# Attention inner product and adapter down projection of a four-stage kernel, merged per sequence

## The chip, the cores and the metric

The kernel runs on one core of one Trainium2 chip. The metric is the device time of one execution in microseconds (us), taken as the median over repeated executions; the kernel before has a median of 876.14 us over 3 runs (875.79 to 876.61).

## The reference, cut to what matters

32 sequences of 128 tokens by 512 features pass through four residual stages. The change touches the first two.

```python
x = x + L0(x)       # attention-like pooling
x = x + L1(x)       # adapter with a profile chosen per sequence, then layer norm
x = x + L2(x)       # stencil over rows and columns plus a reaction term
x = x + L3(x)       # MLP 512 -> 2048 -> 512, gelu, 128 of the outputs from an expert per sequence
# L0:
attn_in = tanh(einsum('bsd,da->bsa', x, W1) + b1)          # the inner product, 512 -> 128
scores  = einsum('bsa,a->bs', attn_in, v)
p       = softmax(where(mask, scores[:, None, :], -1e30))  # mask by prompt type, 3 kinds
pooled  = einsum('bjl,bld->bjd', p, x) / cnt
# L1 (hidden = x + pooled):
z = relu(einsum('bsh,bhk->bsk', hidden, down_w[id]) + down_b[id])   # the down projection, 512 -> 128
y = hidden + einsum('bsk,bkh->bsh', z, up_w[id]) + up_b[id]
```

The kernel computes the down projection on x itself first (u = x·Wd) and mixes u with the softmax weights (identity included) afterwards.

## The kernel before, in words

Sequences go in 16 pairs. A step p runs the MLP (L3) of pair p and, between its parts, the first three stages ("the front") of pair s = p + 1. A step has 16 slots, t = 0 to 15, one for each block of 128 hidden features. Steps 0 and 1 are written out, steps 2 to 13 are a hardware loop, steps 14 and 15 are written out again. There is no scheduler: each engine has its own program, in the order of the code, and semaphores join them. What stands where in a slot comes from the tables `STEADY` (L31) and `LOADS` (L33).

**TensorE (PE), a slot.** `mlp_in(p, t)` (L1080 to L1100): 12 matmuls into `h_ps`, each weight split in a high and a low part (fp32r), three products. Then the front's piece of the slot (`front_piece`). Then `mlp_out(p, t-1)` (L1102 to L1138): 4 matmuls with `h_hi` (L1131) and 2 with `h_lo` (L1136). So `mlp_out` of block t needs `h_hi` one slot after `mlp_in` of it.

**What makes h_hi and h_lo.** In slots 0 to 3, ScalarE (ACT) does one Gelu (L573) and VectorE (DVE) copies `h_hi` (L829) and subtracts `h_lo` (L831). From slot 4 ACT does two Gelus (L571 gives `h_hi`, L573 the full value) and DVE only L831.

**The front before, from pair 3 on.** Slot 0: the inner product of both sequences of the pair, 12 matmuls with the 128 x 128 blocks of W1 as the weights and 256 tokens moving (L1275). ACT: tanh with bias (L580). DVE: penalties of the mask, 6 operations (L844, L852). Slot 1: one fp32 matmul with `vrep` (v repeated over columns) gives the scores of both sequences over all partitions (L1154); DVE adds and takes the maximum (L864, L868); ACT takes the exponentials of both sequences (L589), then splits x of sequence 0 (L596), whose low part is a DVE operation (L803). Slot 2: DVE makes the softmax weights (L883 to L889); PE projects sequence 0 in fp32 (L1164). Slot 3: x of sequence 1 is split. Slots 4 and 6: the weights are turned (L1170). Slots 5 and 7: mixing and pooling (L1175, L1192 to L1196); in slot 5 the projection of sequence 1 (L1164).
**GpSimd (POOL)** adds the residual bases in slot 2 (L525, L526), four operations which wait until the stores of the last pair's output have landed (`stored`), because they write the buffer that is stored.

**SyncE (SP)** issues all DMAs in order. At the start of a step it reads six indices from SBUF. Slot 1: the two stores and one pair of expert loads. Slot 3: another pair of expert loads (which wait for PE, `out_done`), then the down weights of sequence 1. Slot 6: the down weights of the next pair's sequence 0. The up weights go to `uw_sb` in slots 6 and 9.

Of the kernel before, what the change touches and what calls it, by code (L numbers as in the profile page):

```python
# [5 lines left out]
F32 = mybir.dt.float32  # L6
# [7 lines left out]
P = 128  # L14
# [18 lines left out]
LOADS = dict(down=(3, 6), lnb=(6, 9), up=(6, 9), ub=(8, 10), gain=(9, 11), shift=(9, 11), xT=7, x=14)  # L33
# [19 lines left out]
MASK_OPS, LAP_OPS = 8, 12  # L53
VREP_OPS, TAB_OPS = 10, 20
# [22 lines left out]
def build(nc, x, xT, ids, kept_src, once_src, l0_w1, dw, uw, ub, lng, lnb,  # L77
          w1, w2, b2, we, be, out):
    with ExitStack() as ctx:
# [13 lines left out]
        shapes = dict(w1=[P, DC, HID], w2e=[P, HC, W2C], l0_w1=[P, DC, P])  # L93
        with ExitStack() as loaded:
            w1_raw, w2e_raw, l0_w1_raw = (loaded.enter_context(nc.sbuf_tensor(f"{n}_raw", shape, F32))
                                                  for n, shape in shapes.items())
        w1_lo, w2e_lo, l0_w1_lo = (sb(f"{n}_lo", shape, F32R) for n, shape in shapes.items())
        w1_hi, w2e_hi, l0_w1_hi = (sb(f"{n}_hi", shapes[n], F32R) for n in ("w1", "w2e", "l0_w1"))
# [18 lines left out]
        xT_hi, xT_lo = (a[:, :].rearrange("p (c n) -> p c n", c=DC) for a in scratch)  # L117
# [7 lines left out]
        dw_sb = sb("dw_sb", [P, DC, P])  # L125
        uw_sb = sb("uw_sb", [P, D])

        def adapter(k):

            spare = res[:, 0, :].rearrange("p (c n) -> p c n", c=DC)  # L130
            if isinstance(k, int) and k in (1, 3):
                return spare, (res[:, 1, :] if k == 1 else uw_sb[:, :])
            return dw_sb[:, :, :], uw_sb[:, :]
# [44 lines left out]
        half = sb("half", [P, 1])  # L178
        unread = sb("unread", [P, 1])
        nmax = sb("nmax", [P, 2])  # L180
        esum = sb("esum", [P, 2])
        den = sb("den", [P, 2])
        rden = sb("rden", [P, 2])
        stats = sb("stats", [P, 2, 6])
        mv = sb("mv", [P, 2, 2])
        vpe = sb("vpe", [P, 2])
        rstd = sb("rstd", [P, 2])
# [49 lines left out]
        zT_done, z_made, up_done = sem("zT_done"), sem("z_made"), sem("up_done")  # L237
        xT_hi_made, xT_lo_made = sem("xT_hi_made"), sem("xT_lo_made")
# [19 lines left out]
        def _(sp):  # L258
# [25 lines left out]
            def load_down(e, j, k):  # L284
                sp.dma_start(adapter(k)[0], dw[bass.ds(e, 1)].rearrange("a (c p) n -> p (a c) n", p=P)).then_inc(dw_in[j], 16)

            def load_up(e, j, k):
                sp.dma_start(adapter(k)[1], uw[bass.ds(e, 1)].rearrange("a p n -> p (a n)")).then_inc(uw_in[j], 16)
# [48 lines left out]
            def load_front(t, s, j, e, at):  # L337

                k = 2 * s + j
                if t == LOADS["down"][at]:  # L340
                    sp.wait_ge(u_done, k)
                    load_down(e, j, k)
                load_rest(t, s, j, e, at)

            def load_rest(t, s, j, e, at):
# [4 lines left out]
                if t == LOADS["up"][at]:  # L350
                    if isinstance(s, int) and s + j <= SPLIT_FROM:
                        sp.wait_ge(up_done, k)
                    else:
                        sp.wait_ge(wide_lo_made[1 - j], 2 * (s + j - SPLIT_FROM))
                    load_up(e, j, k)
# [7 lines left out]
            def opening():  # L363
# [4 lines left out]
                sp.dma_start(kept[:, :], kept_src).then_inc(kept_in, 16)  # L368
# [29 lines left out]
                sp.wait_ge(up_done, 1)  # L398
# [12 lines left out]
            def step(p, front):  # L411
# [5 lines left out]
                if front:  # L417
                    es_next = [index(1, 2 * s + j) for j in range(2)]
                    e1 = index(0, 2 * s + 1)
                if more:  # L420
                    e2 = index(0, 2 * s + 2)
                for t in range(HC):
# [40 lines left out]
        def _(pool):  # L463
# [7 lines left out]
            def masks():  # L471
                fill(ident[:, :], 0.0)
                fill(after[:, :], 0.0)
                fill(before[:, :], 0.0)
                fill(half[:, :], -0.5)
                fill(lap, 0.0)
                pool.memset(ones_row, 1.0).then_inc(ones_set, 1)
                pool.wait_ge(masks_made, 5)
                mark(ident[:, :], 1.0, 0, 1, -1, ALU.not_equal)
                mark(after[:, :], 1.0, 0, 1, -1, ALU.is_ge)  # L480
                mark(before[:, :], 1.0, 0, -1, 1, ALU.is_ge)
                mark(lap, 1.0, -1, 1, -1, ALU.not_equal)
# [67 lines left out]
        def _(act):  # L550
# [40 lines left out]

            def split_x(s, j):
# [20 lines left out]
            def split_up(s, j):  # L613
# [3 lines left out]
                act.copy(wide_hi[j], adapter(2 * s + j)[1]).then_inc(wide_hi_made[j], 1)  # L617
# [26 lines left out]
            def split_xT(s):  # L644

                act.wait_ge(x3_made, 2 * s)
                act.wait_ge(xT_in, 16 * s)
                act.copy(xT_hi, xT_v).then_inc(xT_hi_made, 1)

            def opening():  # L650
# [6 lines left out]
                act.wait_ge(masks_made, 4)  # L657
                act.activation(rden[:, 0:1], half[:, :], ACT.Tanh)
# [20 lines left out]
                act.activation(unread[:, :], half[:, :], ACT.Gelu)  # L679
# [8 lines left out]
            def step(p, front):  # L688
                s = p + 1
                more = front and not (isinstance(s, int) and s == NPAIR - 1)  # L690
                first = isinstance(p, int) and p == 0
                for t in range(HC):
                    hidden(p, t)
                    if isinstance(p, int) and p == SPLIT_HID_FROM - 2 and t == SPLIT_L0_AT:
                        act.copy(l0_w1_hi[:, :, :], l0_w1_raw[:, :, :]).then_inc(l0_hi_made, 1)
                    if front and not first and t == 0:
# [682 lines left out]
```

## Time and profile before

| | |
|---|---|
| median of 3 runs | 876.14 us |
| profiled execution: its own time | 874.66 us |
| profiled execution: span of the trace | 872.8 us |
| granted TensorE clock in all 40 slices | 9 tenths or more of full speed |
| PE busy | 866.5 us, 99% |
| DVE, ACT, POOL busy | 71%, 53%, 13% |
| pair period in the loop (400.73 to 453.84 us) | 53.11 us |
| DMA | 126.21 MB, mean 145 GB/s |

The span is what the trace covers of the program; 1.9 us lie around it in the profiled execution. Matmuls are pipelined: a row's duration runs longer than the distance from its start to the next row's start, so what a group costs PE is read from starts.

### The profile page before, as it was taken

What the parts mean: (1) busy time and instruction counts of PE and PEld (TensorE: products, weight loads), DVE (VectorE), ACT (ScalarE), POOL (GpSimd) and SP (SyncE); (2) the same over time, 40 slices, a digit from 0 to 9 for tenths busy, and PEclk for the clock granted to TensorE, in tenths of its full rate; (3) what the DMA queues carried; (4) which work ended last, traced back from release to release, by engine and by line L of the source; (5) the groups of instructions that cost most, each with busy time, mean ns of one, the idle gap of its engine ahead of it and who ended that gap; (6) DMA issues with size and microseconds to landing.
All of it is one profiled execution on the core that took longest, in us unless ns stands there. A gap on an engine that the chain in (4) does not pass through costs nothing.

```text
span 872.8 us, 18906 instructions
## 1 busy us (share of the span) xinstructions
PE 866.5 (99%) x5524; PEld 780.3 (89%) x5524; DVE 621.3 (71%) x1299; ACT 464.2 (53%) x990; POOL 112.6 (13%) x161
## 2 busy tenths in 40 slices
PE   9999999999999999999999999999999999999998
PEld 6888999999899999999999999999999999998997
DVE  6889577776867868687685777768778686776721
ACT  2865546455555654646555465555555546455432
POOL 4030111110111100111001111001111001110100
PEclk9999999999999999999999999999999999999999
DMA  8985453644636345363544536445363453633300
GB/s 283 332 280 169 120 153 115 171 132 126 161 108 198 103 139 157 115 191 103 148 145 128 161 113 167 135 126 150 112 198 101 140 164 111 186 107 109 100 2 24
DMA packets 145512, 126.21 MB, mean 145 GB/s; under 512 B 12552, under 2 KB 113544, under 8 KB 145486
## 3 DMA queue, kind: packets, MB, share of 16 engines
q1 hardware_dynamic: 144798, 125.61, 48.0%
q10 hardware_dynamic: 688, 0.30, 0.1%
q8 instruction: 11, 0.18, 0.1%
q14 instruction: 15, 0.12, 0.0%
HBM read 101.75 MB, written 8.39 MB: 126 GB/s over the span
## 4 chain that ended last, share of the span: by engine, by line
PE 98%; DVE 1%; ACT 0%; issue 0%; DVEq 0%; ACTq 0%
PE h_ps L1098 42%; PE acc L1131 27%; PE acc L1136 13%; PE turn L1164 3%; PE sc L1275 2%; PE sc L1154 1%; PE wide L1184 1%; PE sc L1175 1%; PE wide L1192 1%; PE turn L1192 1%; PE wide L1194 1%; PE turn L1194 1%; PE turn L1196 1%; PE wide L1196 1%; PE turn L1184 1%; PE small L1217 1%
## 5 line engine op out<-in xcount | busy, mean ns | idle before, releaser
L571 ACT ACTIVATE h_hi<-h_ps,kept 128x256 fp32r<-128x256 f32 x196 | 93.4, 476 | 293.7 <-PE h_ps L1098 293.7
L831 DVE TENSOR_TENSOR h_lo<-h_ps,h_hi 128x256 fp32r<-128x256 f32 x256 | 108.0, 422 | 173.7 <-ACT h_ps L573 171.7
L1131 PE MATMUL acc<-w2e_hi,h_hi 128*128 128x512 f32 x510 | 211.8, 415 | 0.0
L1131 PE MATMUL acc<-w2e_lo,h_hi 128*128 128x512 f32 x510 | 201.1, 394 | 0.0
L1098 PEld LDWEIGHTS h_ps<-x3T_hi,w_hi 128*128 128x128 f32 x1024 | 155.7, 189 | 19.9
L1098 PE MATMUL h_ps<-x3T_hi,w_lo 128*128 128x256 f32 x1024 | 164.5, 283 | 0.0
L1098 PE MATMUL h_ps<-x3T_lo,w_hi 128*128 128x256 f32 x1024 | 164.5, 283 | 0.0
L1098 PE MATMUL h_ps<-x3T_hi,w_hi 128*128 128x256 f32 x1024 | 163.1, 282 | 0.0
L1136 PE MATMUL acc<-w2e_hi,h_lo 128*128 128x512 f32 x510 | 158.4, 391 | 0.0
L573 ACT ACTIVATE h_ps<-h_ps,kept 128x256 f32<-128x256 f32 x256 | 114.7, 448 | 54.6 <-PE h_ps L1098 48.1
L1098 PEld LDWEIGHTS h_ps<-x3T_lo,w_hi 128*128 128x128 f32 x1024 | 141.0, 191 | 0.0
L1098 PEld LDWEIGHTS h_ps<-x3T_hi,w_lo 128*128 128x128 f32 x1024 | 140.7, 191 | 0.1
L1136 PEld LDWEIGHTS acc<-w2e_hi,h_lo 128*128 128x128 f32 x510 | 95.6, 188 | 22.6 <-DVE h_lo L831 0.6
L798 DVE TENSOR_TENSOR w2e_lo<-w2e_raw,w2e_hi 128x512 fp32r<-128x512 f32 x120 | 106.0, 884 | 6.3 <-ACT w2e_hi L563 6.2
L1131 PEld LDWEIGHTS acc<-w2e_lo,h_hi 128*128 128x128 f32 x510 | 96.6, 189 | 13.8 <-issue 0.7
L1131 PEld LDWEIGHTS acc<-w2e_hi,h_hi 128*128 128x128 f32 x510 | 96.4, 189 | 13.2 <-issue 0.7
L525 POOL TENSOR_TENSOR res<-x,b_sb 128x384 f32<-128x384 f32 x32 | 33.4, 1044 | 323.1 <-DMA out_x<-res 303.9
L563 ACT CAST w2e_hi<-w2e_raw 128x512 fp32r<-128x512 f32 x120 | 74.4, 621 | 0.0
L510 POOL TENSOR_TENSOR rstd<-vpe,half 128x1 f32<-128x1 f32 x32 | 18.8, 588 | 309.4 <-DVE vpe L921 309.4
L514 POOL TENSOR_TENSOR ya<-xt 128x510 f32<-128x510 f32 x31 | 32.2, 1037 | 82.8 <-DVE xt L935 82.8
L803 DVE TENSOR_TENSOR scratch<-xt,scratch 128x512 fp32r<-128x512 f32 x28 | 27.9, 998 | 20.4 <-ACT scratch L596 20.4
L829 DVE CAST h_hi<-h_ps 128x256 fp32r<-128x256 f32 x60 | 25.2, 420 | 10.2 <-ACT h_ps L573 10.2
(197 smaller groups left out, 1013.6 us busy)
## 6 DMA issues: line engine op xcount, KB each, us to landing
w2e_raw<-in_we SPq DMA_DIRECT2D x256, 128.0 KB, 2.2
scratch<-xt SPq DMA_DIRECT2D x60, 224.0 KB, 3.5
xt<-in_x SPq DMA_DIRECT2D x16, 512.0 KB, 3.6
out_x<-res SPq DMA_DIRECT2D x32, 256.0 KB, 2.1
lnb_sb<-in_lnb SPq DMA_DIRECT2D x31, 256.0 KB, 4.3
uw_sb<-in_uw SPq DMA_DIRECT2D x31, 256.0 KB, 4.6
lng_sb<-in_lng SPq DMA_DIRECT2D x31, 256.0 KB, 4.2
dw_sb<-in_dw SPq DMA_DIRECT2D x30, 256.0 KB, 3.5
```

The costliest lines, as they stand in the source:

```text
L514: pool.tensor_tensor(ya[:, j, 1:D - 1], xt[:, j, 0:D - 2], xt[:, j, 2:D], ALU.add).then_inc(nb_made, 1)
L525: pool.tensor_tensor(res[:, j, 0:SH], x3[:, j, 0:SH], b2_sb[:, :], ALU.add).then_inc(res_made, 1)
L563: act.copy(experts_of(w2e_hi, c), experts_of(w2e_raw, c)).then_inc(e_hi_made, 1)
L571: act.activation(h_hi[:, t % 2, :], h_slot(t), ACT.Gelu, bias=b1_sb[:, t:t + 1]).then_inc(hi_by_act, 1)
L573: act.activation(h_slot(t), h_slot(t), ACT.Gelu, bias=b1_sb[:, t:t + 1]).then_inc(gelu_made, 1)
L798: dve.tensor_tensor(experts_of(w2e_lo, c), experts_of(w2e_raw, c), experts_of(w2e_hi, c).bitcast(F32), ALU.subtract).then_inc(e_lo_made, 1)
L803: dve.tensor_tensor(wide_lo[j], source, wide_hi[j].bitcast(F32), ALU.subtract).then_inc(wide_lo_made[j], 1)
L831: dve.tensor_tensor(h_lo[:, t % 2, :], h_slot(t), h_hi[:, t % 2, :].bitcast(F32), ALU.subtract).then_inc(h_lo_made, 1)
L1098: last = pe.matmul(h_slot(t), w[:, c, t * P:(t + 1) * P], v[:, c, :], start=(c == 0 and i == 0), stop=(c == DC - 1 and i == 2))
L1131: pe.matmul(acc[j][:, :], h_hi[:, t % 2, j * P:(j + 1) * P], w[:, t, cols], start=(t == 0 and i == 0), stop=False)
L1136: last = pe.matmul(acc[j][:, :], h_lo[:, t % 2, j * P:(j + 1) * P], w2e_hi[:, t, cols], start=False, stop=(t == HC - 1))
L1164: last = pe.matmul(dst, xT_of(s)[:, c, j * P:(j + 1) * P], adapter(2 * s + j)[0][:, c, :], start=(c == 0), stop=(c == DC - 1))
```

## The change

From pair 3 on (13 of the 16 pairs) the inner product and the down projection become one group of 12 matmuls per sequence. W1 and the sequence's down weights lie side by side in `both_hi`, `both_lo` (names `l_dw_hi`, `l_dw_lo` in the rows); the tokens of one sequence are the weights of the matmul and the 256 columns of both matrices move. Tokens are now on the partitions, so that b1 is added by DVE from a broadcast row, tanh has no bias, and the product with v is a DVE multiply and a DVE reduce into one column; PE turns that column, broadcast, into the score row (`late_score`). All of this goes by sequence: sequence 0 in slots 0 to 2, sequence 1 in slots 3 to 5. The down weights are split in high and low parts, by ACT and DVE: those of sequence 0 in slot 14 of the step before, those of sequence 1 in slot 1; sequence 1's are the first load of a step. x of sequence 0 is split in slot 2, not 1, that of sequence 1 in slot 4, not 3. The up weights go to `ya` and are loaded in slots 1 and 3. The masks need 4 operations for each pair instead of 6.

```diff
-LOADS = dict(down=(3, 6), lnb=(6, 9), up=(6, 9), ub=(8, 10), gain=(9, 11), shift=(9, 11), xT=7, x=14)
+
+LATE = dict(inner=(0, 3), scores=(1, 4), soft=(2, 5), split_x=(2, 4), down=1, down_next=14)
+LOADS = dict(down=(3, 6), lnb=(6, 9), up=(1, 3), ub=(8, 10), gain=(9, 11), shift=(9, 11), xT=7, x=14)
...
-                if t == LOADS["down"][at]:
+                if t == (0 if at == 0 and not (isinstance(s, int) and s < SPLIT_HID_FROM) else LOADS["down"][at]):
                     sp.wait_ge(u_done, k)
                     load_down(e, j, k)
...
+            def split_down(s, j):
+                act.wait_ge(dw_in[j], 16 * (s + 1))
+                act.copy(dw_hi, dw_sb).then_inc(dw_hi_made, 1)
+
+            def keep_projected(s, j):
+                act.wait_ge(u_done, 2 * s + j + 1)
+                act.wait_ge(zT_done, 2 * s)
+                act.copy(th_of(j), sc[:, 0, P:2 * P]).then_inc(u_copied, 1)
+
+            def inner_tanh(s, j):
+                act.wait_ge(biased_made, 2 * (s - SPLIT_HID_FROM) + j + 1)
+                act.activation(sc[:, 0, 0:P], sc[:, 0, 0:P], ACT.Tanh).then_inc(tanh_made, 1)
...
+            def add_inner_bias(s, j):
+
+                dve.wait_ge(u_copied, 2 * s + j + 1)
+                dve.wait_ge(rows_in, 32)
+                dve.tensor_tensor(sc[:, 0, 0:P], sc[:, 0, 0:P], b1_row[:, :], ALU.add).then_inc(biased_made, 1)
+
+            def weigh(s, j):
+                n = 2 * (s - SPLIT_HID_FROM) + j + 1
+                dve.wait_ge(tanh_made, n)
+                dve.tensor_tensor(sc[:, 0, 0:P], sc[:, 0, 0:P], vrep[:, :], ALU.mult).then_inc(weighed_made, 1)
+                dve.wait_ge(weighed_made, n)
+                dve.wait_ge(sc_done, 2 * s - 3 + j)
+                dve.tensor_reduce(score_of[:, j:j + 1], sc[:, 0, 0:P], AX.X, ALU.add).then_inc(summed_made, 1)
...
+            def inner_and_project(s, j):
...
+                for c in range(DC):
+                    for i, (v, w) in enumerate(((xT_hi, both_hi), (xT_hi, both_lo), (xT_lo, both_hi))):
+                        last = pe.matmul(sc[:, 0, :], v[j][:, c, :], w[:, c, :], start=(c == 0 and i == 0),
+                                         stop=(c == DC - 1 and i == 2))
+                last.then_inc(u_done, 1)
+
+            def late_score(s, j):
+
+                pe.wait_ge(summed_made, 2 * (s - SPLIT_HID_FROM) + j + 1)
+                pe.wait_ge(u_copied, 2 * s + j + 1)
+                pe.transpose(sc[:, 1, j * P:(j + 1) * P], score_of[:, j:j + 1].to_broadcast([P, P]),
+                             ident[:, :]).then_inc(sc_done, 1)
...
+                if late and t == LATE["scores"][1]:
+                    late_score(s, 1)
...
+                    if front and t == LATE["scores"][0] and not (isinstance(s, int) and s < SPLIT_HID_FROM):
+                        late_score(s, 0)
```

On PE, in slot 4 of a loop step, this stood before (L1098 is `mlp_in`, L1170 turns the weights of sequence 0, L1131 and L1136 are `mlp_out` of block 3):

```order
L1098 MATMUL h_ps<-x3T_hi,w_hi 128x256 x4
L1098 MATMUL h_ps<-x3T_hi,w_lo 128x256 x4
L1098 MATMUL h_ps<-x3T_lo,w_hi 128x256 x4
L74 REGISTER_ALU
L1169 REGISTER_ALU
L1170 MATMUL small<-ident,prob 128x128
L1110 REGISTER_ALU
L1131 MATMUL acc<-w2e_hi,h_hi 128x512
```

And now (L1193 is `mlp_in`, L1376 `late_score` of sequence 1, L1226 `mlp_out`):

```order
L1193 MATMUL h_ps<-x3T_hi,w_hi 128x256 x4
L1193 MATMUL h_ps<-x3T_hi,w_lo 128x256 x4
L1193 MATMUL h_ps<-x3T_lo,w_hi 128x256 x4
L1375 REGISTER_ALU
L1376 MATMUL sc<-ident,few 128x128
L76 REGISTER_ALU
L1265 MATMUL small<-ident,prob 128x128
L1205 REGISTER_ALU
L1226 MATMUL acc<-w2e_hi,h_hi 128x512
```

PE has a new matmul here that waits for the sum of sequence 1 (`summed_made`), and everything after it stands behind it.

On DVE, this stood before from slot 1 to the end of the softmax weights in slot 2 (L803 is the low part of x of sequence 0, L829 and L831 make `h_hi` and `h_lo` of block 2, L883 to L889 the softmax weights; the low part of the expert weights, L798, and block 3's `h_hi` and `h_lo` come next):

```order
L803 TENSOR_TENSOR scratch<-xt,scratch 128x512
L825 REGISTER_ALU
L829 CAST h_hi<-h_ps 128x256
L830 REGISTER_ALU
L831 TENSOR_TENSOR h_lo<-h_ps,h_hi 128x256
L882 REGISTER_ALU
L883 REGISTER_ALU
L883 TENSOR_TENSOR den<-esum,cnt 128x2
L884 REGISTER_ALU
L886 RECIPROCAL rden<-den 128x2
L889 SCALAR_TENSOR_TENSOR prob<-prob,rden,ident 128x128 x2
```

And now, from the end of the softmax weights of sequence 0 in slot 2 to the sum of sequence 1 in slot 3 (L843 is the low part of x, L838 that of the expert weights; L869, L871 make block 3's `h_hi`, `h_lo`; L883, L888, L891 are bias, product with v and sum):

```order
L842 ISA
L843 TENSOR_TENSOR scratch<-xt,scratch 128x512
L837 REGISTER_ALU
L838 TENSOR_TENSOR w2e_lo<-w2e_raw,w2e_hi 128x2x2x128
L865 REGISTER_ALU
L869 CAST h_hi<-h_ps 128x256
L870 REGISTER_ALU
L871 TENSOR_TENSOR h_lo<-h_ps,h_hi 128x256
L881 REGISTER_ALU
L883 TENSOR_TENSOR sc<-sc,b_row 128x128
L888 TENSOR_TENSOR sc<-sc,vrep 128x128
L891 TENSOR_REDUCE few<-sc 128x1
```

The split of x went from ahead of block 2's `h_hi` to behind the softmax weights, and the sum of sequence 1 stands behind all of it.

On ACT, this is slots 1 to 3 now (L615 exponential, L602 high part of the down weights, L581 Gelu, L622 high part of x, L607 copy of u, L611 tanh):

```order
L615 ACT_TABLE_LOAD
L615 ACTIVATE prob,kept<-prob,kept 128x128
L601 ISA
L602 CAST l_dw_hi<-l_dw_raw 128x4x128
L575 REGISTER_ALU
L581 ACT_TABLE_LOAD
L581 ACTIVATE h_ps<-h_ps,kept 128x256
L621 REGISTER_ALU
L622 CAST scratch<-xt 128x512
L571 CAST w2e_hi<-w2e_raw 128x2x2x128
```

Before, both exponentials and the high part of x stood where one exponential and the down weights stand now; a second visit to Exp with its two table loads is new in slots 4 and 5.

## Rows read from the trace of the kernel before

**Rows 1.** First part of the page: busy us, share of the span, instructions.

```profile
PE 866.5 (99%) x5524; PEld 780.3 (89%) x5524; DVE 621.3 (71%) x1299; ACT 464.2 (53%) x990; POOL 112.6 (13%) x161
```

**Rows 2.** Timeline of PE, a loop pair's slots 0 to 4: start, us, operation.

```profile
400.73 0.46 PE L1275 MATMUL sc<-scratch,l_w_hi 128*128 128x256 f32 x2
...
402.21 0.64 PE L1098 MATMUL h_ps<-x3T_hi,w_hi 128*128 128x256 f32 x4
...
405.47 0.63 PE L1098 MATMUL h_ps<-x3T_hi,w_hi 128*128 128x256 f32 x4
...
406.89 1.06 PE L1164 MATMUL turn<-dw_sb,xT_raw 128*128 128x128 f32 x8
...
409.17 0.65 PE L1098 MATMUL h_ps<-x3T_hi,w_hi 128*128 128x256 f32 x4
...
410.61 0.40 PE L1131 MATMUL acc<-w2e_hi,h_hi 128*128 128x512 f32 x1
...
412.00 0.64 PE L1098 MATMUL h_ps<-x3T_hi,w_hi 128*128 128x256 f32 x4
...
413.44 0.27 PE L1170 MATMUL small<-ident,prob 128*128 128x128 f32 x1
...
414.93 0.64 PE L1098 MATMUL h_ps<-x3T_hi,w_hi 128*128 128x256 f32 x4
```

**Rows 3.** Timeline of ACT, same pair, end of slot 1 to slot 2.

```profile
406.49 0.40 ACT L589 ACTIVATE prob<-prob,nmax 128x128 f32<-128x128 f32 x1 [0.89 <-DVE nmax L868]
...
407.28 0.60 ACT L596 CAST scratch<-xt 128x512 fp32r<-128x512 f32 x1
407.90 1.28 ACT L573 ACT_TABLE_LOAD   x1
409.19 0.45 ACT L573 ACTIVATE h_ps<-h_ps,kept 128x256 f32<-128x256 f32 x1
```

**Rows 4.** Timeline of DVE, same pair, slots 1 to 3.

```profile
406.03 0.42 DVE L868 TENSOR_REDUCE nmax<-prob 128x2 f32<-128x256 f32 x1
...
409.68 0.42 DVE L829 CAST h_hi<-h_ps 128x256 fp32r<-128x256 f32 x1 [0.39 <-ACT h_ps L573]
...
410.86 0.61 DVE L889 SCALAR_TENSOR_TENSOR prob<-prob,rden,ident 128x128 f32<-128x128 f32 x2
411.39 0.68 DVE L798 TENSOR_TENSOR w2e_lo<-w2e_raw,w2e_hi 128x512 fp32r<-128x512 f32 x1
411.99 0.42 DVE L829 CAST h_hi<-h_ps 128x256 fp32r<-128x256 f32 x1
...
412.79 0.68 DVE L803 TENSOR_TENSOR scratch<-xt,scratch 128x512 fp32r<-128x512 f32 x1
```

**Rows 5.** Groups by line and form, DVE then ACT: busy us, mean ns of one.

```profile
L807 DVE TENSOR_TENSOR side_lo<-sc,side_hi 128x128 fp32r<-128x128 f32 x28 | 7.9, 281 | 0.0
...
L623 ACT ACTIVATE sc<-sc,kept 128x128 f32<-128x128 f32 x28 | 9.5, 338 | 0.8
```

**Rows 6.** Line L803 alone: duration of one, ns, min/median/max.

```profile
L803 DVE TENSOR_TENSOR scratch<-xt,scratch x28: 679/688/1424, 88.7 to 784.5; 128x512 fp32r<-128x512 f32 x28
L803 DVE TENSOR_TENSOR scratch<-uw_sb,scratch x28: 679/682/683, 100.0 to 800.0; 128x512 fp32r<-128x512 f32 x28
```

**Rows 7.** Timeline of POOL, same pair: first and last residual operation.

```profile
406.35 1.00 POOL L525 TENSOR_TENSOR res<-x,b_sb 128x384 f32<-128x384 f32 x1 [20.61 <-DMA out_x<-res]
...
408.70 0.91 POOL L526 TENSOR_TENSOR res<-x,be_sb 128x128 f32<-128x128 f32 x1
```

**Rows 8.** Timeline of SP's DMA issues, end of a step and start of the next.

```profile
397.57 0.93 SPq L322 DMA_DIRECT2D w2e_raw<-in_we  x2
403.28 1.00 SPq L335 DMA_DIRECT2D out_x<-res  x2
```

**Rows 9.** Tile dw_sb: time from issue to landing.

```profile
DMA to landing us min/median/max: 2.7/3.5/5.9
```

**Rows 10.** Timeline of DVE at the end of a step, before slot 0 of the next.

```profile
451.90 0.69 DVE L967 TENSOR_TENSOR x3T_lo<-wide,x3T_hi 128x512 fp32r<-128x512 f32 x1 [0.47 <-ACT x3T_hi L642]
```

More of the change, by code:

```diff
@@ L432, in step @@
                         load_expert_bias(es_next, s)
+                    if isinstance(p, int) and p == SPLIT_HID_FROM - 2 and t == 4:
+                        sp.wait_ge(sc_done, SPLIT_HID_FROM)
+                        for i, row in enumerate((b1_row, vrep)):
+                            sp.dma_start(row[:, :], l0_rows[i:i + 1, :].rearrange("a n -> (a n)").partition_broadcast(P)).then_inc(rows_in, 16)
                     if front and not first:
                         load_front(t, s, 1, e1, 0)
+                    for j in range(2 if front else 0):
+                        if t == LOADS["up"][j] and not (first and j == 0):
+                            sp.wait_ge(x3_made, 2 * s)
+                            load_up(e1 if j else e0, j, 2 * s + j)
                     if first:
@@ L677, in opening @@
                 exponentials(1)
-                act.activation(unread[:, :], half[:, :], ACT.Gelu)
+                act.activation(unread, half, ACT.Gelu)
                 split_turned(0, 0)
@@ L724, in step @@
                             split_experts_hi(p + ahead, c)
+                    if more and not first and t == LATE["down_next"]:
+                        split_down(s + 1, 0)
                 if front:
@@ L1014, in step @@
                 first = isinstance(p, int) and p == 0
+                late = not (isinstance(s, int) and s < SPLIT_HID_FROM)
                 for t in range(HC):
@@ L1017, in step @@
                         add_residual(p - 1)
+                    if front and late and t == LATE["soft"][1]:
+                        late_soft(s, 1)
                     if isinstance(p, int) and p == SPLIT_HID_FROM - 2 and t == SPLIT_L0_AT:
@@ L1031, in step @@
                         k = 2 * s + j
-                        if t == STEADY["split_x"][j] and not first:
+                        if t == (LATE if late else STEADY)["split_x"][j] and not first:
                             split_wide_lo(xt[:, j, :], j, 2 * (s - SPLIT_FROM) + 1)
@@ L1266, in front_piece @@
                     pe.wait_ge(z_made, 2 * s)
                     need(pe, side_lo_made[1], 2 * (s - SPLIT_FROM))
[L1268 removed]
+                    if late:
+                        inner_and_project(s, 0)
+                    else:
                         plain_hid(s)
[L1270 to L1277 removed]
```

234 lines of the change are left out of this document (140 added, 94 removed).

## The prediction

> **What bounds the kernel now.** I read the page first: TensorE is busy for 99% of the span, no other engine for more than 71% [rows 1]. The timeline of PE shows how: one group starts where the one before lets it, with no wait in a loop pair. So two things can move the time: what PE has to do, and whether PE must wait. I price PE's work from start to start [rows 2]. The inner product costs 1.48 us (400.73 to 402.21). A `mlp_in` costs 1.44 (412.00 to 413.44), a `mlp_out` 1.39 (410.61 to 412.00). From 402.21 to 405.47 stand `mlp_in`, the score matmul and `mlp_out`: the score costs 3.26 - 1.44 - 1.39 = 0.43. A projection with one `mlp_out` takes 2.28 (406.89 to 409.17): 0.89 by itself. A transposition with one `mlp_out` takes 1.49 (413.44 to 414.93): 0.10. Then come ACT and DVE in the same slots, since PE's feed runs through them: the Gelu of block 2 starts only at 409.19, behind two exponentials, a split and a table load [rows 3], although its `mlp_in` ended near 406.9 [rows 2].
>
> **PE's work, before and after.** Out of each of the 13 pairs go the inner product 1.48, the score 0.43 and two projections at 0.89: 3.69 us. In come two groups of 12 matmuls with 256 moving columns, the shape and number of the old inner product, 2 x 1.48, and two transpositions at 0.10: 3.16 us. PE saves 0.53 us for each pair, 6.9 us in all, if it still never waits.
>
> **Sequence 0 fits.** The new order puts PE at `late_score` of sequence 0 at 400.73 + 1.48 + 1.44 + 1.39 = 405.04. DVE has its bias, product and sum ready near 404.7 by my count of its operations at the distances of this pair, two mask operations fewer. Margin 0.3. The low part of the down weights added in slot 14 (0.60, as L798 in 411.39 to 411.99 [rows 4]) goes ahead of an idle 0.47 [rows 10]; about 0.15 reaches slot 0.
>
> **Sequence 1 does not.** On the path now: PE reaches its `late_score` after, from 405.04, a transposition 0.10, `mlp_in` 2, `mlp_out` 1, `mlp_in` 3, the merged group 1.48, `mlp_out` 2, `mlp_in` 4: 405.04 + 0.10 + 3 x 1.44 + 2 x 1.39 + 1.48 = 413.72. What must be ready by then goes through ACT and DVE, in this order:
>
> Start of the Gelu of block 2. DVE's maximum ended at 406.45 before (406.03 + 0.42 [rows 4]). Now the bias, product and sum stand ahead of it, two mask operations don't, and add and maximum are of half width: about 0.2 later, so the exponential starts near 406.7. Two exponentials took 0.79 (406.49 to 407.28), one takes 0.40: 407.1. The down weights must have landed too. SP reads one index more: six and the loop's turn took at most 403.28 - 398.50 = 4.8 us [rows 8], so one is below 0.8; with 0.4 their issue is near 403.7, and with the median of 3.5 to landing [rows 9] they are there at 407.2. Both meet. Then the split 0.62 and the table load 1.29 [rows 3]: the Gelu starts at about 409.1, against 409.19 before. So far nothing is lost.
>
> From this Gelu to the sum. Before, Gelu to L798 took 411.39 - 409.19 = 2.20. One of two softmax-weight operations goes (0.61 for two, about 0.26 for the second): 1.94. Now L803 stands here, 0.60 at the distance of a 128 x 512 operation, where it used to run before this Gelu, while DVE waited. Then L798 0.60 and `h_hi`, `h_lo` of block 3 0.80 (411.99 to 412.79) [rows 4]. Sum 3.94: DVE comes to the bias of sequence 1 at 413.0, when PE has had the group ready for 2 us. Then, each waiting for the last: bias 0.28, tanh on ACT 0.34, product 0.28, sum 0.28 [rows 5], with some 0.04 for each of three handovers: 414.3. PE must load its weights after that: with its semaphore 0.19 (the L1170 transposition's own record is 0.27, of which 0.10 is its distance). PE starts at 414.5, not at 413.72: a wait of 0.78 us, larger than what was saved.
>
> **POOL.** The residual operations start when the stores have landed, 406.35, and end at 408.70 + 0.91 = 409.61 [rows 7]. The stores now stand behind a seventh index and the down weights, about 1.0 later. So POOL works from 407.4 to 410.6 or longer. L803 on x took 688 ns in half of its runs and up to 1424 in others, the same line on `uw_sb` 679 to 683 [rows 6], and in this pair it overlapped POOL. It now runs at 411.0, at POOL's end; the new low part of the down weights (two operands in SBUF, like L803) runs at 407.8, in the middle, with 1.0 us of margin to PE's group at 409.41. Ends: nothing, or 0.74 for L803 and as much for L798 behind it, 1.5 together. I take 0.2, nearer the lower end, because they only brush.
>
> The Trainium skill, "SBUF — State Buffer", section on the shared port, says that a VectorE instruction with two SBUF inputs contends with a GpSimd instruction that reads SBUF, and that the loser blocks for the whole instruction. By that rule, the trace's two populations of L803 are blocked and free runs; it speaks against this change, and if L803 met a whole POOL operation every time, the loss would be at the upper end.
>
> **The sum.** 13 x (0.78 + 0.2 - 0.53) = 13 x 0.45 = +5.9 us. The profiled execution took 874.66 us (span 872.8, 1.9 around it), which gives 880.6; the median of the runs is 1.5 above the profiled one, so 882.0. The opening's fewer mask operations and the moved up weights are costed at nothing: the first run beside DMAs that DVE waits for anyway, the second are issued slots before their use; if that cover fails, the opening pays once, not 13 times.
>
> **Slots 4 to 7.** The second visit to Exp: after block 4's two Gelus (`mlp_in` 4 ends near 413.9, so they end near 414.9), load 1.28, exponential and copies 1.1, x and expert splits 1.2, load 1.29: block 5's first Gelu ends near 419.9; `mlp_out` 5 comes near 421.3 by the prices of [rows 2] (414.5, two transpositions 0.2, two `mlp_out` 2.8, two `mlp_in` 2.9, the pooling of slot 5 about 0.8, and a transposition). Covered by some 1.4 us; without that cover each us costs 13.
>
> The Trainium skill, "ScalarE: Activation LUTs", section "What ACT_TABLE_LOAD costs", gives 1283 ns for the load plus about 1380 ns of drain for each switch. This trace agrees with the load and not with the drain: 407.90 + 1.28 = 409.18, and the Gelu starts at 409.19 [rows 3]. By the page, slots 4 and 5 would need 2.8 more than I counted.
>
> **The rivals.**
>
> *No wait, faster.* The chain to sequence 1's sum is 0.8 us or more shorter: handovers overlap, or the Gelu of block 2 starts earlier since two exponentials became one. Then the 6.9 stay: 869.2. It decides at a wait of 0.53. For it: the Gelu chain is built from many small distances. Against: 3.94 of them are the distances of this very pair. A chance of 0.17 for a wait below 0.38, with all or part of the gain.
>
> *A wash.* Wait between 0.38 and 0.65: within 0.2% (1.75 us, about what a measurement of this kernel can tell from no change): 0.15.
>
> *The down weights are late.* ACT stands in order behind `dw_in`. With the longest landing, 5.9 [rows 9], instead of 3.5, the Gelu of block 2 is 2.4 later, and the wait grows by as much: 13 x 2.4 = 31 us, 913. Against: only the queue's first transfers of a step are near it. Also here: ACT crowded in slot 5, by a drain of 2.8 less 1.4 of cover, 1.4 x 13 = +18, 900; the trace speaks against it. Together 0.08.
>
> *The change doesn't do what it says*, if the merged group ran slower than 1.48: for each 0.1 of it, 26 groups give 2.6 us. Nothing in the shape speaks for it.
>
> **How the numbers follow.** Forecast 0.60, with its own range: wait 0.65 (below the worked 0.78, no POOL) to 1.5 (POOL's half of the upper end): 13 x 0.12 = +1.6 to 13 x 0.97 = +12.6, that is 878 to 889. The low rival 0.17, the wash 0.15, the late ones 0.08. For 8 in 10 the range leaves out the full gain (below 872) and the long tails above 890. Faster 0.17, same 0.15, slower 0.68.
>
> **What would show it.** PE idle or its weight load idle before `late_score`, waiting for DVE L891, 0.8 to 1.0 us, 13 times, all for sequence 1, none for sequence 0. PE's groups at 1.48 and 0.10. DVE: L843 behind L908, partly stretched by POOL. ACT: block 2's Gelu about where it was. The prediction is wrong if PE's row shows no wait at `late_score`, if the wait stands in another slot (block 2's or 5's `mlp_out`, the merged group), or if ACT idles ahead of L602 for a DMA.

## The result and the profile after

| | before | after |
|---|---|---|
| median (4 runs each) | 875.96 us (874.62 to 876.61) | 886.98 us (886.92 to 888.23) |
| profiled execution, its span | 872.8 us | 885.1 us |
| mean period of a loop pair | 53.12 us | 54.01 us |

The ratio is 1.0131, 95% interval 1.0114 to 1.0149: the change costs 11.0 us, where 5.9 were forecast. The time lies inside the range. The period is the distance of the first transposition of the layer norm's x, from pair to pair: 130.07 to 820.59 before, 130.77 to 832.90 after, over 13. So 13 x 0.89 = 11.6 of the 12.3 us of span are lost in the pairs, and 0.7 ahead of pair 3.

First part of the page after (busy us, share, instructions), against [rows 1]:

```profile
PE 863.6 (98%) x5472; PEld 772.9 (87%) x5472; DVE 656.7 (74%) x1437; ACT 512.7 (58%) x1068; POOL 107.5 (12%) x159
```

PE has 2.9 us less busy time and the span is 12.3 longer. What PE waited for, from the table of waits (engine, line, releaser: us in total, times, longest):

```profile
PE sc L1376 <- DVE few L891: 14.4, 13, 1.3
```

That is `late_score` of sequence 1, once for each pair; sequence 0's, the same line, is not among the waits. The timeline of PE for the pair that [rows 2] shows (start, us, operation):

```profile
406.03 0.28 PE L1368 MATMUL sc<-l_dw_hi,scratch 128*128 128x256 f32 x1
...
407.47 0.64 PE L1193 MATMUL h_ps<-x3T_hi,w_hi 128*128 128x256 f32 x4
...
410.30 0.27 PE L1376 MATMUL sc<-ident,few 128*128 128x128 f32 x1
...
414.66 0.28 PE L1368 MATMUL sc<-l_dw_hi,scratch 128*128 128x256 f32 x1
...
416.10 0.40 PE L1226 MATMUL acc<-w2e_hi,h_hi 128*128 128x512 f32 x1
...
420.34 0.32 PE L1376 MATMUL sc<-ident,few 128*128 128x128 f32 x1 [1.26 <-DVE few L891]
420.57 0.30 PE L1265 MATMUL small<-ident,prob 128*128 128x128 f32 x1
```

The merged group takes 1.44 both times (406.03 to 407.47, 414.66 to 416.10). From the first group to the score of sequence 1 pass 14.31 us. The kernel of experiment 7 below, in which PE does not wait there, needs 359.36 - 346.47 = 12.89 for the same stretch: the score starts 1.42 late. The table shows 1.26 of it as idle time. The other 0.16 lies inside the `mlp_in` row ahead: in a full stream the next row starts 0.48 behind such a row (417.96 to 418.44 is one distance), while its recorded length is 0.64. On average the lateness is 14.4/13 + 0.16 = 1.27.

The weight loads (PEld) show a cost behind the wait as well. In experiment 7 each load runs 0.10 or 0.11 ahead of its matmul; here the score's load starts with the matmul, and the next one 0.03 ahead of its own. First the changed kernel, then experiment 7:

```profile
420.34 0.13 PEld L1376 LDWEIGHTS sc<-ident,few 128*128 128x128 f32 x1 [1.46 <-issue]
420.54 0.14 PEld L1265 LDWEIGHTS small<-ident,prob 128*128 128x128 f32 x1
```

```profile
359.26 0.13 PEld L1381 LDWEIGHTS sc<-ident,few 128*128 128x128 f32 x1
359.36 0.14 PEld L1270 LDWEIGHTS small<-ident,prob 128*128 128x128 f32 x1
```

ACT and DVE in the same slots, against [rows 3] and [rows 4]:

```profile
409.59 1.28 ACT L615 ACT_TABLE_LOAD   x1
412.05 0.40 ACT L615 ACTIVATE prob<-prob,kept 128x128 f32<-128x128 f32 x1 [1.17 <-DVE kept L899]
...
412.45 0.60 ACT L602 CAST l_dw_hi<-l_dw_raw 128x512 fp32r<-128x512 f32 x1
413.07 1.28 ACT L581 ACT_TABLE_LOAD   x1
414.36 0.45 ACT L581 ACTIVATE h_ps<-h_ps,kept 128x256 f32<-128x256 f32 x1
```

```profile
414.85 0.42 DVE L869 CAST h_hi<-h_ps 128x256 fp32r<-128x256 f32 x1 [1.07 <-ACT h_ps L581]
415.30 0.42 DVE L871 TENSOR_TENSOR h_lo<-h_ps,h_hi 128x256 fp32r<-128x256 f32 x1
415.65 0.83 DVE L904 TENSOR_TENSOR kept<-kept,cnt 128x1 f32<-128x1 f32 x1
416.51 0.16 DVE L906 RECIPROCAL few<-kept 128x1 f32<-128x1 f32 x1
416.70 0.35 DVE L908 SCALAR_TENSOR_TENSOR prob<-prob,few,ident 128x128 f32<-128x128 f32 x1
416.97 0.68 DVE L843 TENSOR_TENSOR scratch<-xt,scratch 128x512 fp32r<-128x512 f32 x1
417.58 0.69 DVE L838 TENSOR_TENSOR w2e_lo<-w2e_raw,w2e_hi 128x512 fp32r<-128x512 f32 x1
418.18 0.42 DVE L869 CAST h_hi<-h_ps 128x256 fp32r<-128x256 f32 x1
418.63 0.42 DVE L871 TENSOR_TENSOR h_lo<-h_ps,h_hi 128x256 fp32r<-128x256 f32 x1
418.97 0.29 DVE L883 TENSOR_TENSOR sc<-sc,b_row 128x128 f32<-128x128 f32 x1
419.59 0.30 DVE L888 TENSOR_TENSOR sc<-sc,vrep 128x128 f32<-128x128 f32 x1 [0.33 <-ACT sc L611]
419.92 0.29 DVE L891 TENSOR_REDUCE few<-sc 128x1 f32<-128x128 f32 x1
```

Read them as one chain: table load, Gelu of block 2, its parts, the softmax weights of sequence 0 (L904, L906, L908), two low parts (L843, L838), the parts of block 3, the bias of sequence 1 (L883), tanh, product, sum, and then PE. DVE idles for 1.07 and then works without a gap to the bias, which PE's group made possible at 416.1. One row stands out: L904, which multiplies the sum of the exponentials by the count to get the softmax denominator, works on 128 x 1 elements and takes 0.83; the reciprocal of the same size behind it takes 0.16. POOL at that time, against [rows 7]:

```profile
414.04 1.02 POOL L533 TENSOR_TENSOR res<-x,b_sb 128x384 f32<-128x384 f32 x1 [23.00 <-DMA out_x<-res]
...
415.43 1.03 POOL L533 TENSOR_TENSOR res<-x,b_sb 128x384 f32<-128x384 f32 x1
416.41 0.47 POOL L534 TENSOR_TENSOR res<-x,be_sb 128x128 f32<-128x128 f32 x1
```

L904 ends at 416.48, with the end of POOL's third residual operation (415.43 + 1.03 = 416.46). Its own view gives min/median/max in ns over the sequences of the 13 pairs:

```profile
L904 DVE TENSOR_TENSOR kept<-kept,cnt x26: 150/282/874, 145.7 to 802.3; 128x1 f32<-128x1 f32 x26
```

The 13 of sequence 1 are the short ones, those of sequence 0 take 0.41 to 0.87, and each of them ends within 0.03 of the end of a POOL operation. Before, POOL had finished at 409.61 [rows 7], 0.9 ahead of the same product (L883 there, at 410.48). Part of why POOL is later shows on SP, against [rows 8]: the stores (L340), which stood at 403.28 with the inner product at 400.73, that is 2.55 behind it, now stand 3.77 behind 406.03, after the down weights.

```profile
409.14 0.38 SPq L290 DMA_DIRECT2D l_dw_raw<-in_dw  x1
409.80 1.00 SPq L340 DMA_DIRECT2D out_x<-res  x2
```

### The profile page after: what moved, and what is told of

Its sections match the earlier page's. It is cut to its first block, busy times and chain, and to the rows that moved or that the text cites. A ratio compares the mean times of both kernels' runs of the same rounds, so it can differ in the third digit from the quotient of the medians.

```text
span 885.1 us, 19127 instructions
## 1 busy us (share of the span) xinstructions
PE 863.6 (98%) x5472; PEld 772.9 (87%) x5472; DVE 656.7 (74%) x1437; ACT 512.7 (58%) x1068; POOL 107.5 (12%) x159
## 4 chain that ended last, share of the span: by engine, by line
PE 60%; DVE 19%; issue 9%; ACT 6%; SPq 4%; DVEq 1%; DMA 1%; POOL 0%; ACTq 0%
PE h_ps L1193 27%; PE acc L1226 17%; PE acc L1231 8%; DVE h_hi L869 2%; DVE w2e_lo L838 2%; ACT L581 2%; DVE res L860 2%; ACT h_ps L581 1%; DVE x L1033 1%; DVE x L1026 1%; DVE scratch L1160 1%; DVE h_lo L871 1%; SPq L327 1%; DVE kept L904 1%; DVE sc L888 1%
## 5 line engine op out<-in xcount | busy, mean ns | idle before, releaser
L1226 PE MATMUL acc<-w2e_hi,h_hi 128*128 128x512 f32 x510 | 207.2, 406 | 0.0
L871 DVE TENSOR_TENSOR h_lo<-h_ps,h_hi 128x256 fp32r<-128x256 f32 x256 | 107.9, 422 | 128.0 <-ACT h_ps L581 125.9
L1226 PE MATMUL acc<-w2e_lo,h_hi 128*128 128x512 f32 x510 | 201.3, 395 | 0.0
L1193 PEld LDWEIGHTS h_ps<-x3T_hi,w_hi 128*128 128x128 f32 x1024 | 154.7, 189 | 18.7
L1193 PE MATMUL h_ps<-x3T_hi,w_lo 128*128 128x256 f32 x1024 | 164.5, 283 | 0.0
L1193 PE MATMUL h_ps<-x3T_lo,w_hi 128*128 128x256 f32 x1024 | 164.5, 283 | 0.0
L1193 PE MATMUL h_ps<-x3T_hi,w_hi 128*128 128x256 f32 x1024 | 164.2, 283 | 0.0
L1193 PEld LDWEIGHTS h_ps<-x3T_lo,w_hi 128*128 128x128 f32 x1024 | 141.1, 192 | 0.0
L1193 PEld LDWEIGHTS h_ps<-x3T_hi,w_lo 128*128 128x128 f32 x1024 | 140.9, 191 | 0.1
L581 ACT ACTIVATE h_ps<-h_ps,kept 128x256 f32<-128x256 f32 x256 | 114.7, 448 | 44.1 <-PE h_ps L1193 37.6
L1226 PEld LDWEIGHTS acc<-w2e_lo,h_hi 128*128 128x128 f32 x510 | 96.6, 189 | 14.1 <-issue 0.7
L838 DVE TENSOR_TENSOR w2e_lo<-w2e_raw,w2e_hi 128x512 fp32r<-128x512 f32 x120 | 105.9, 883 | 3.7 <-ACT w2e_hi L571 3.5
L1226 PEld LDWEIGHTS acc<-w2e_hi,h_hi 128*128 128x128 f32 x510 | 96.5, 189 | 13.3 <-issue 0.7
L518 POOL TENSOR_TENSOR few<-few 128x1 f32<-128x1 f32 x32 | 18.8, 587 | 295.5 <-DVE few L995 295.5
L1368 PE MATMUL sc<-l_dw_hi,scratch 128*128 128x256 f32 x208 | 41.7, 283 | 0.0
L869 DVE CAST h_hi<-h_ps 128x256 fp32r<-128x256 f32 x60 | 25.1, 418 | 17.7 <-ACT h_ps L581 17.7
```

The costliest lines, as they stand in the source:

```text
L581: act.activation(h_slot(t), h_slot(t), ACT.Gelu, bias=b1_sb[:, t:t + 1]).then_inc(gelu_made, 1)
L838: dve.tensor_tensor(experts_of(w2e_lo, c), experts_of(w2e_raw, c), experts_of(w2e_hi, c).bitcast(F32), ALU.subtract).then_inc(e_lo_made, 1)
L869: dve.tensor_copy(h_hi[:, t % 2, :], h_slot(t)).then_inc(hi_by_dve, 1)
L871: dve.tensor_tensor(h_lo[:, t % 2, :], h_slot(t), h_hi[:, t % 2, :].bitcast(F32), ALU.subtract).then_inc(h_lo_made, 1)
L1193: last = pe.matmul(h_slot(t), w[:, c, t * P:(t + 1) * P], v[:, c, :], start=(c == 0 and i == 0), stop=(c == DC - 1 and i == 2))
L1226: pe.matmul(acc[j][:, :], h_hi[:, t % 2, j * P:(j + 1) * P], w[:, t, cols], start=(t == 0 and i == 0), stop=False)
```

## The experiments

All kernels are the changed kernel with the edit shown. Medians of before beside them: 874.95 (experiments 1 to 4), 875.87 (5 to 8), 876.62 (9). Where a wait is asked about, I read periods in the profiled executions, since the opening alone differs by up to 2 us between kernels: its last mark stands at 129.71 to 131.67.

**1. The wait removed at PE.** `late_score` of sequence 1 goes behind `mlp_out` of slot 4.

```diff
-                if late and t == LATE["scores"][1]:
-                    late_score(s, 1)
...
-                    if front and t == LATE["scores"][0] and ...:
-                        late_score(s, 0)
+                    for j in range(2 if front and ... else 0):
+                        if t == LATE["scores"][j]:
+                            late_score(s, j)
```

> One row is moved on TensorE: the score transposition of sequence 1 goes behind the mlp_out of slot 4, as that of sequence 0 already stands in slot 1. Everything else is the changed kernel. Theory (the whole loss is TensorE's wait at this row, 1.42 us for each of 13 pairs from 418.92 to 420.34): TensorE comes 1.39 us later to the row and waits 0 to 0.1; the time falls by 13 x 1.39 = 18 us, from 887.0 to about 869, which is the kernel before less the 13 x 0.53 us of TensorE work saved, plus the 0.7 us of the opening. Rival (the wait hides others behind it: DVE and ACT are late in slots 4 to 6 as well, with the second pair of table loads): half or more of the 18 us comes back as waits at mlp_out of blocks 4 or 5, 878 or more.

Measured: 873.73 (10 runs), ratio 0.9983 (0.9961 to 1.0005), period 52.93. The wait at the score is gone and with it 1.08 us of each pair, where 1.39 were expected. So most of the loss did lie there. But the period stays above what PE's work alone would give, because a wait came back in slot 5, at the mixing matmul, whose weight load now waits for some 0.3 us each time:

```profile
PEld sc L1270 <- issue: 4.9, 15, 0.5
```

**2. Only POOL moved.** The residual operations wait until PE has done `mlp_in` of block 4, so that sequence 0's softmax weights are over when they run.

```diff
                     if t == RES_AT:
+                        if front:
+                            pool.wait_ge(h_done, HC * p + 5)
                         residual(p)
```

> GpSimd's residual operations of slot 2 get one more wait: until TensorE has done the mlp_in of block 4. They then run beside slots 4 and 5 and not beside DVE's softmax weights of sequence 0. Theory (DVE's 128 x 1 operation L904, two inputs in SBUF, is blocked by a running residual operation: 0.41 to 0.87 us in place of 0.15, about 0.54 too much on average, and that is what the wait is larger than the 0.78 of the prediction by): L904 at 0.15 in all pairs, the wait 0.8 to 0.9, 13 x 0.54 = 7 us less: 880. Rival (L904 is long for another reason, its inputs from ACT for instance): L904 stays at 0.4 to 0.9 and the time at 887.

Measured: 879.56 (9 runs), ratio 1.0056 (1.0038 to 1.0074), period 53.48. L904 (L906 in this kernel) is short in all 26 sequences, and the wait that is left has the size that was worked out without POOL:

```profile
L906 DVE TENSOR_TENSOR kept<-kept,cnt x26: 148/151/153, 144.9 to 794.8; 128x1 f32<-128x1 f32 x26
PE sc L1378 <- DVE few L893: 7.3, 13, 0.6
```

7.3/13 + 0.16 = 0.72 for each pair, against a forecast of 0.78. POOL's share is therefore 54.01 - 53.48 = 0.53 a pair, 7 us in all. L904 alone accounts for it: in the changed kernel its 13 long runs take 0.68 on average, 0.53 more than 0.15.

**3. Only VectorE's order.** The low part of x and that of the expert weights go behind the sum of sequence 1.

```diff
+                    if front and late and t == LATE["inner"][1]:
+                        split_wide_lo(xt[:, 0, :], 0, 2 * (s - SPLIT_FROM) + 1)
+                        split_experts_lo(p, EPER - 2)
...
```

(The rest of the edit takes both calls out of slot 2.)

> On DVE the low part of x of sequence 0 and the low part of the expert weights of slot 2, 0.60 us each by their distances, go behind the sum of sequence 1 in slot 3. No operation is added or removed. Theory (the chain from block 2's Gelu to the sum is DVE's own work in order): the sum is ready 1.2 us earlier, the wait is 0.2 instead of 1.42, 13 x 1.2 = 15.7 us less: 871. Rival (the chain is set by ACT or by the u copy, DVE only seems to be busy): the wait stays above 1 us, 884 or more.

Measured: the profiled execution took 870.83, as expected (871); the median is 874.17 (10 runs, 870.83 to 875.93), ratio 0.998 (0.9959 to 1.0), period 52.82. The list of waits has none of PE for the sum any more, and from start to start PE comes to the score at most 0.24 late, 0.06 on average, although L904 still suffers:

```profile
356.14 0.75 DVE L904 TENSOR_TENSOR kept<-kept,cnt 128x1 f32<-128x1 f32 x1
```

So the two low parts of 0.6 us each ahead of the bias make nearly all of the wait: without them next to nothing of it is left even beside POOL. Since the profiled execution was the fastest of the ten, I rest this on the period and the waits, not on the median.

**4. The late rival made true.** The down weights of sequence 1 are loaded one slot later.

```diff
-                if t == (0 if at == 0 and not ...
+                if t == (1 if at == 0 and not ...
```

> The down weights of sequence 1 are loaded in slot 1, behind the stores and a pair of expert loads, and not first of the step. Theory (they and the exponential meet at ACT's split of them with a few tenths of margin; ACT stands in order, with block 2's Gelu behind it): the load is issued at about 412.0 instead of 409.1, lands near 415.2 instead of 412.4, ACT's split and Gelu come 2.5 to 2.8 us later, and TensorE waits in slot 3 at the merged group or mlp_out 2, and less at the score; L904 is free of GpSimd, which starts 0.6 earlier. Together 1.8 to 2.3 us for each pair: 910 to 917. Rival (that load has slack, the exponential alone holds ACT): 880 to 888.

Measured: 910.5 (4 runs), ratio 1.0405 (1.0373 to 1.0438), period 55.72. The wait at the score stays and a second one appears at the merged group, which needs these weights:

```profile
PE sc L1368 <- issue: 18.2, 12, 2.3
PE sc L1376 <- DVE few L891: 12.6, 11, 1.2
```

The load's place in the pair is worth some 23 us. The rival's price (913) was near right, and the change as it is avoids it. The lateness alone costs more than 23: POOL's operations end here before sequence 0's softmax weights begin, and L904 takes 0.15 or 0.16 in all 13 pairs. Against experiment 2, where it is free too, the loss is 910.5 - 879.56 = 31 us.

This run also shows what made the stores land late in the changed kernel. Here they stand ahead of the down weights, and POOL starts 3.02 behind their issue:

```profile
418.30 1.00 SPq L340 DMA_DIRECT2D out_x<-res  x2
421.32 1.01 POOL L533 TENSOR_TENSOR res<-x,b_sb 128x384 f32<-128x384 f32 x1 [21.20 <-DMA out_x<-res]
```

Over the 12 loop steps this time is 3.01 to 3.08 us here, 3.06 to 3.13 in the kernel before, and 4.00 to 4.36 in the changed kernel, whose stores are issued right behind the down weights.

**5. Experiments 1 and 2 together.**

> The moved score row of e1 and the later residual operations of e2 together. In e1 TensorE's wait at the score was gone, and about 0.3 us per pair came back in slot 5, at the mixing matmul, which waits for the turned weights that ACT copies behind the exponential of sequence 1. Theory (that exponential is late because the score row now stands 1.39 us later, whatever GpSimd does): the pair period stays near the 52.9 us of e1, 872 to 873. Rival (it was late because DVE's L904 was blocked and its chain with it): the remaining wait goes too, period 52.6, 869.

Measured: 871.99 (8 runs), ratio 0.9948 (0.9928 to 0.9968), period 52.76. The expected 52.9 was too high: with POOL out of the way another 0.16 goes, of the 0.39 that still separate experiment 1 from the 52.54 of experiment 9.

**6. x split earlier.** `split_x=(2, 4)` becomes `split_x=(1, 4)`.

```diff
-LATE = dict(inner=(0, 3), scores=(1, 4), soft=(2, 5), split_x=(2, 4), down=1, down_next=14)
+LATE = dict(inner=(0, 3), scores=(1, 4), soft=(2, 5), split_x=(1, 4), down=1, down_next=14)
```

> One part of the change undone: x of sequence 0 is split in slot 1 again, as before, not in slot 2; everything else is the changed kernel. Theory (the part is about neutral: L843 leaves DVE's chain to the sum, 0.60 us, and ACT's half of it, 0.5 to 0.6 us, goes ahead of block 2's Gelu, from which the chain starts): the wait at the score changes by less than 0.3 us, 883 to 890. Rival (the move into the third slot is what costs, since L843 used to run in DVE's idle time): the wait falls by 0.6 us, 13 x 0.6 = 8 us less, 879.

Measured: 883.66 (4 runs), ratio 1.0087 (1.0057 to 1.0116), period 53.73, 0.28 less than in the changed kernel. Splitting x in the third slot costs next to nothing by itself: what leaves one end of the chain comes in at the other, since ACT then splits x ahead of the Gelu of block 2. And of the 0.28, 0.21 is L904, which takes 0.47 on average here, not 0.68, because it meets POOL's operations at another point.

```profile
PE sc L1376 <- DVE few L891: 10.7, 13, 0.9
```

**7. Experiments 2 and 3 together.**

> The DVE order of e3 and the later residual operations of e2 together; the score row stays where the changed kernel has it. e3's period was 52.82 us with waits of about 0.2 left at the score, with L904 still blocked in it. Theory (what is left there is the blocked L904, about 0.54): TensorE no longer waits at all in a loop pair and the period is the 53.12 of the kernel before less the 0.53 of work saved, 52.59; the time is 13 x 0.23 = 3 us below e3's profiled 870.9: 868. This also measures the 0.53. Rival (TensorE's saving is smaller than counted from starts, and e3 was already free of waits): no change against e3, 871.

Measured: 871.29 (8 runs), ratio 0.9941 (0.9919 to 0.9964), period 52.77. PE comes to the score at its due time and yet 52.59 is missed by 0.18. The timeline of PE shows where, in slot 5 (ahead of the mixing matmul stands `mlp_in`, which should end at 360.97 + 1.44 = 362.41), and that of ACT shows why:

```profile
359.36 0.27 PE L1381 MATMUL sc<-ident,few 128*128 128x128 f32 x1
...
360.97 0.65 PE L1198 MATMUL h_ps<-x3T_hi,w_hi 128*128 128x256 f32 x4
...
362.57 0.46 PE L1275 MATMUL sc<-prob,th 128*128 128x128 f32 x2
362.79 0.47 PE L1292 MATMUL wide<-scratch,side_hi 128*128 128x512 f32 x1
```

```profile
360.53 1.28 ACT L617 ACT_TABLE_LOAD   x1
361.82 0.40 ACT L617 ACTIVATE prob<-prob,kept 128x128 f32<-128x128 f32 x1
...
362.23 0.24 ACT L635 COPY prob<-small 128x128 f32<-128x128 f32 x1
```

The copy of sequence 0's turned weights, which the mixing matmul takes as its weights, stands behind sequence 1's table load and exponential, and ends at 362.47. The profile names only "issue" as the releaser of this weight load (L1275). Where it does, the operand's producer on another engine is still worth a look.

**8. Experiments 1, 2 and 3 together.**

> All three edits: score row behind mlp_out, DVE order, later residual operations. Theory (e7 leaves nothing to wait for at the score; moving the row only makes the exponential of sequence 1 later, and the mixing matmul of slot 5 waits as in e1): 0 to 4 us above e7. Rival (a later score row gives room that e7 still lacks): 1 us or more below e7.

Measured: 872.11 (11 runs), ratio 0.9959 (0.9942 to 0.9976), period 52.77, as in 7. With the sum already in time, moving the score does nothing.

**9. The copy ahead of the exponential,** on the kernel of experiment 7.

```diff
                         if t == LATE["scores"][j]:
+                            if j == 1:
+                                copy_weights(s, 0, at_of[0])
+                                round_weights(s, 0)
                             exponential(s, j)
...
```

(The rest of the edit takes the two calls out of their old place.)

> The kernel of both orders together (sequence 1's sum ahead of two low parts on VectorE, residual bases later on GpSimd), and now ScalarE copies and rounds the turned softmax weights of sequence 0 in slot 4 ahead of sequence 1's exponential and its table load, not behind them. Theory: in that kernel the copy ended at 362.47 (362.23 + 0.24), when TensorE was due at the mixing matmul at 362.41 by the distance of its matmuls, and with the weight load behind it the matmul came at 362.57 and its second one 0.22 later in place of 0.14. The copy now comes some 1.6 us earlier, so the 0.16 to 0.24 goes: period of a loop pair 52.50 to 52.58 in place of 52.74, the profiled execution near 868 if the opening is as in that kernel (870.2 there). Rival: the idle of the weight load, which the profile puts down to issue, is TensorE's own (two loads in a row behind each other), then the period stays 52.74 and the time 870 to 872. A second rival: the exponential of sequence 1, 0.3 us later now, and the table load behind it make a Gelu of slot 5 late; then the wait appears at the parts of the MLP behind slot 5 and the period is above 52.74.

Measured: 868.41 (6 runs, 867.25 to 871.43), ratio 0.9917 (0.9896 to 0.9938), period 52.54, inside the expected 52.50 to 52.58. The copy stands at 359.55, and the mixing matmul starts when `mlp_in` lets it (360.08 + 1.43 = 361.51), with the next one 0.14 behind it and not 0.22:

```profile
359.55 0.27 ACT L635 COPY prob<-small 128x128 f32<-128x128 f32 x1
```

```profile
360.08 0.65 PE L1201 MATMUL h_ps<-x3T_hi,w_hi 128*128 128x256 f32 x4
...
361.51 0.38 PE L1278 MATMUL sc<-prob,th 128*128 128x128 f32 x2
361.65 0.47 PE L1295 MATMUL wide<-scratch,side_hi 128*128 128x512 f32 x1
```

Both rivals of that run fall. This version beats both kernels: 0.8% under the one before, 2.1% under the changed one.

## Why the prediction was right in its direction and short in its size

- **PE's work saved, forecast 0.53 a pair.** Experiment 9, without a wait in the pair that the profile names, has a period 0.58 below before: 7.5 us, against 6.9. With the merged group at its measured 1.44 for 1.48 the forecast would have been 0.61. The rival of a slower merged group falls.
- **Sequence 0 fits.** Right: its score is on time in 12 of the 13 pairs and 0.19 late in the first.
- **The Gelu of block 2 is not late.** It was forecast 409.1 - 400.73 = 8.37 behind the pair's first group, and is 414.36 - 406.03 = 8.33 behind it. The way there is as worked out too: the exponential starts at 412.05 - 406.03 = 6.02 (forecast 406.7 - 400.73 = 5.97), the split of the down weights at 6.42 (forecast 6.47), and the load follows.
- **PE waits for sequence 1's sum, 0.78 a pair without POOL.** Right in place, line and count. In size 0.72 (experiment 2), where 0.78 was forecast. The rivals "no wait" and "a wash" fall with it.
- **POOL, forecast 0.2 a pair.** This is the step that failed, a term of the sum that was mis-sized: it is 0.53 on average (experiment 2), and in the pair shown L904 lasts 0.68 longer than its own 0.15. The prediction looked for the collision at the two wide operations L843 and L838 and expected it to brush them. They run free (0.68, 0.69); the small L904 ahead of them is hit, in each of the 13 pairs, because POOL starts later than I had it: 414.04 is 8.01 behind the group, where I had 407.4 - 400.73 = 6.67. The stores are issued 3.77 behind it, near the 3.55 that I had (2.55 and 1.0), but from issue to POOL's start pass 414.04 - 409.80 = 4.24 us, where 406.35 - 403.28 = 3.07 passed before [rows 7, 8]: with the down weights' transfer right ahead of them the stores land 1.2 later, and in experiment 4, without it, they do not. I had kept the old landing. Of the ends I gave, nothing and 1.5, the value nearer the lower one was the wrong choice. 13 x (0.53 - 0.2) = 4.3 us.
- **The opening, costed at nothing.** In the profiled execution it pays 0.7 once. In step 0 PE waits 0.89 for DVE, and no such wait is in PE's list before:

```profile
69.29 0.74 PE L1231 MATMUL acc<-w2e_hi,h_lo 128*128 128x512 f32 x2 [0.89 <-DVE h_lo L871]
```

That the change costs this in general is not shown. The kernels of experiments 1, 3, 4 and 6 have the same opening as the changed one, and in their profiled executions the mark at its end stands at 131.43, 130.10, 129.71 and 130.64, with 130.07 before and 130.77 here; in 1, 4 and 6 PE has no wait at this place.

- **What follows the wait, a term that the sum did not have.** 13 x (0.72 + 0.53 - 0.58) = 8.7, and 0.7 for the opening: 9.4 of the 12.3 us of span. The remaining 2.9, 0.22 a pair, stand behind the score: there the changed kernel takes 420.34 to 422.17 = 1.83 from the score to the next `mlp_in`, and experiment 7 takes 359.36 to 360.97 = 1.61. It is 1.82 or 1.83 in all 13 pairs of the changed kernel and 1.60 or 1.61 in all 13 of experiment 7. The two transpositions after the wait stand 0.23 and 0.11 from their next rows (420.34, 420.57, 420.68) in place of 0.11 and 0.02 (359.36, 359.47, 359.49), because their weight loads no longer run ahead of them (the PEld rows above). The prediction counted a weight load of 0.19 in front of the score, and nothing behind it. In the runs PE starts 0.13 behind the end of the sum (419.92 + 0.29 = 420.21 to 420.34), and the loads cost it time behind that start.
- **The two sums side by side.** The forecast had 5.9 us and the span grew by 12.3. Of the 6.4 between them POOL is 4.3, the rows behind the score 2.9 and the opening 0.7; the wait and PE's saving, at 0.72 and 0.58 where 0.78 and 0.53 were forecast, give back 1.4. So the range held the measured time although one term was sized too small and another was left out.
- **Slots 4 to 7 covered.** Right for the Gelus: no `mlp_out` of blocks 4 to 7 is in the list of waits. But it looked at the Gelus alone. The copy of the turned weights stands behind the same table load, and once the score no longer waits it is the next thing that is late (experiments 7 and 9), by 0.23 a pair.
- **Late down weights.** Rightly held unlikely. The median landing after is 3.7 us (3.5 in [rows 9]), and experiment 4 shows what the rival costs.

"SBUF — State Buffer" of the Trainium skill says, in "Who interferes with whom", that a VectorE instruction with two SBUF inputs contends with a GpSimd instruction that reads SBUF, and that the one which comes second blocks fully. The trace agrees: the 13 long runs of L904 end with a POOL operation, and with POOL elsewhere (experiment 2) 26 of 26 take 148 to 153 ns. By that rule the upper end should have been weighed more, since a blocked instruction loses what is left of the other's, whatever its own size.

"ScalarE: Activation LUTs" of the Trainium skill, "What ACT_TABLE_LOAD costs", counts a drain of about 1380 ns with each table load. This trace disagrees: the load at 413.07 starts 0.02 after the cast ahead of it (412.45 + 0.60 = 413.05), ends at 413.07 + 1.28 = 414.35, and the Gelu starts at 414.36.

## What to carry to other kernels

When PE is the bound and never waits, price a change by the work that it takes from PE and then by the longest chain through the other engines to what PE needs next; here 7.5 us of saved work turned into a loss of 11 because three engines stood in one chain. Order on each engine is cheap to change: two low parts and one copy moved on DVE and ACT, and one wait moved on POOL, brought some 18 us. Where a GpSimd stretch moves, look at every small DVE instruction with two SBUF operands that it now lies beside, not at the large ones alone.

## What the runs showed of the hardware that I had not expected

A VectorE operation on 128 x 1 elements with two SBUF operands took 0.41 to 0.87 us beside a GpSimd operation, and 0.15 without; the reciprocal with one operand right behind it kept its 0.16 while GpSimd's next operation ran (416.51, beside 416.41 + 0.47). The starts of PE's rows show more lateness than the idle time in the table of waits, by 0.16 behind an `mlp_in` whose row is 0.64 long at a distance of 0.48. After the wait the weight loads no longer ran ahead of their matmuls, and this cost 0.22 more in the rows behind the score, in each of 13 pairs. Stores issued 0.4 to 0.7 us behind another load of the same queue released their waiter 4.00 to 4.36 us after issue, and 3.01 to 3.08 without that load ahead (experiment 4).
